# Extra TensorE matmuls in the loop of layer 0

## The diff under test

A helper sends matmuls of the identity with the projection weights into WIDE; nothing reads the products. Two of 512 columns stand ahead of the turn of y, one of 256 columns between that turn and the up projection, and one of 512 columns between the turn of the attention output and its projection. The last one first waits until VectorE has taken the projected x out of WIDE.

```diff
@@ -504,6 +504,13 @@
                 pe.wait_ge(S["y1_ready"], k + 1)
                 nc.tensor.transpose(PB, Y1[:], IDF[:]).then_inc(S["y1t_ps"], 1)
 
+            def keep_busy(k, evacuated, widths):
+
+                need(pe, "h_ready", k)
+                need(pe, "qkvb_ev", evacuated)
+                for width in widths:
+                    nc.tensor.matmul(WIDE[:, 0:width], IDF[:], WQKVB[:, 0:width], start=True, stop=True)
+
             def ffn_up(k, evacuated):
                 pe.wait_ge(S["y1t_ev"], k + 1)
                 need(pe, "h_ready", k)
@@ -572,7 +579,9 @@
                 if has(1):
                     scores(i + 1, 0)
                 if has(-6):
+                    keep_busy(i - 6, evacuated, (512, 512))
                     turn_y1(i - 6)
+                    keep_busy(i - 6, evacuated, (256,))
                     ffn_up(i - 6, evacuated)
                     ffn_gate(i - 6)
                 if has(1) and g == 3:
@@ -601,6 +610,10 @@
                     project_x(i + (8 if g == 3 else 7))
                 if has(-5):
                     turn_attention(i - 5)
+                if has(-6):
+                    need(pe, "qkvb_ev", i + (9 if g == 3 else 8) if g > 0 and proj else 0)
+                    keep_busy(i - 5, evacuated, (512,))
+                if has(-5):
                     output_projection(i - 5)
 
             def last_front(pe):
```

## The computation

```python
# layer 0, attention, for q, k, v of shape (batch, head, token, 8)
dist2 = q_norm2 + k_norm2_t - 2.0 * qk
denom = jnp.maximum((1.0 - q_norm2) * (1.0 - k_norm2_t), EPS)
cosh_arg = jnp.maximum(1.0 + 2.0 * dist2 / denom, 1.0 + EPS)
dist = jnp.arccosh(cosh_arg) / (sqrt_c + EPS)
attn = jax.nn.softmax(-dist / math.sqrt(HEAD_DIM), axis=-1)
out = jnp.einsum('bhls,bhsd->bhld', attn, v)
out = out.transpose(0, 2, 1, 3).reshape(B, L, D) @ Wo.T + bo
out = out + (query @ Wb.T + bb)
...
x = _layernorm(x + out)
# layer 0, feed-forward, hidden size 384
gate = jnp.einsum('bsd,hd->bsh', x, wg)
up = jnp.einsum('bsd,hd->bsh', x, wu)
x = _layernorm(x + jnp.einsum('bsh,dh->bsd', jax.nn.silu(gate) * up, wd))
```

## Baseline

| quantity | before |
|---|---|
| time, median of 3 runs | 1672.51 us (1668.58 to 1673.36) |
| profiled execution, its own time | 1673.53 us |
| profiled execution, span | 1671.3 us |
| TensorE matmuls busy | 1082.6 us, 65% |
| VectorE busy | 1293.2 us, 77% |
| ScalarE busy | 1149.3 us, 69% |
| mean granted TensorE clock | 0.732 of full speed |
| from 200 to 1000 us: ScalarE busy | 744.1 of 800 us |
| from 200 to 1000 us: VectorE busy | 706.5 of 800 us |

### Its profile

The page is one execution under the profiler, slowest core; times in us unless marked ns, Lnnn a source line. Parts: engine busy times, 40 slices in busy tenths (PEclk is TensorE's granted clock), DMA queues, the critical chain, the costliest instruction groups (busy, mean ns, idle before and its releaser), DMA issues. The chain is left out here.

```text
span 1671.3 us, 13101 instructions
## 1 busy us (share of the span) xinstructions
PE 1082.6 (65%) x3638; PEld 472.4 (28%) x3638; DVE 1293.2 (77%) x2234; ACT 1149.3 (69%) x876; POOL 460.4 (28%) x460
## 2 busy tenths in 40 slices
PE   2345555667657656766676566565218988889797
PEld 1011112222223222222222222223114453454544
DVE  5987788899889898889989878834776858878611
ACT  1589999899899899899989999972103333233221
POOL 3223223214114113213312311101543524524400
PEclk8566577667666766776766767676658989999999
DMA  1788998898898978987988899670000000000000
GB/s 43 174 183 173 186 182 175 173 187 163 175 187 179 182 163 178 194 164 165 190 175 171 174 188 180 133 172 0 0 0 0 1 0 13 0 13 0 0 13 13
DMA packets 120902, 194.97 MB, mean 117 GB/s; under 512 B 75616, under 2 KB 86624, under 8 KB 104416
## 3 DMA queue, kind: packets, MB, share of 16 engines
q0 software_dynamic: 18432, 134.23, 40.1%
q1 hardware_dynamic: 102368, 59.56, 15.9%
HBM read 40.39 MB, written 2.36 MB: 26 GB/s over the span
## 5 line engine op out<-in xcount | busy, mean ns | idle before, releaser
L1379 DVE SCALAR_TENSOR_TENSOR u<-scores,u 128x1024 f32<-128x1024 f32 x256 | 301.3, 1219 | 60.3 <-PE scores L463 57.8
L475 PE MATMUL bc_pv<-w,v_group 128*9 128x512 f32 x1024 | 253.9, 677 | 44.5 <-ACT w L830 44.5
L463 PE MATMUL scores<-op_qk 64*128 64x512 bf16 x512 | 185.7, 482 | 109.4 <-DVE u L1379 99.2
L830 ACT ACTIVATE w<-w,curvature_sb 128x2048 f32<-128x2048 f32 x128 | 245.8, 1991 | 0.4
L1360 DVE TENSOR_SCALAR u<-recip_q_bc,recip_k 128x512 f32<-128x512 f32 x512 | 217.7, 488 | 34.1 <-DMA v<-u 33.4
L824 ACT ACTIVATE w<-v 128x2048 f32<-128x2048 f32 x128 | 235.1, 1900 | 3.0 <-DMA v<-u 2.7
L699 PE MATMUL scores<-u,qk_rows 128*128 128x512 f32 x512 | 221.6, 595 | 0.0
L1092 POOL DMA_DIRECT2D v<-u x128 | 113.3, 888 | 368.9 <-ACT u L805 271.4
L1388 DVE SCALAR_TENSOR_TENSOR v<-u 128x2048 f32<-128x2048 f32 x64 | 149.4, 2338 | 0.3 <-issue 0.3
L808 ACT ACTIVATE v<-v 128x2048 f32<-128x2048 f32 x64 | 120.5, 1900 | 20.4 <-DVE v L1388 20.3
L699 PEld LDWEIGHTS scores<-u,qk_rows 128*128 128x128 f32 x512 | 98.0, 192 | 124.2 <-issue 122.7
(11 more groups left out here) (268 smaller groups left out, 1863.6 us busy)
## 6 DMA issues: line engine op xcount, KB each, us to landing
v<-u POOLq DMA_DIRECT2D x128, 1024.0 KB, 10.5
recip_q_bc<-recip_q_rows SPq DMA_DIRECT2D x128, 256.0 KB, 3.6
op_qk<-qk_rows SPq DMA_TRANSPOSE x128, 3.8
qk_rows<-in_h SPq DMA_DIRECT2D x2, 1024.0 KB
out_x<-x_res SPq DMA_DIRECT2D x8, 256.0 KB, 2.4
x_in<-in_x SPq DMA_DIRECT2D x24, 64.0 KB, 3.2
qk_rows<-in_w SPq DMA_DIRECT2D x3, 256.0 KB
u<-in_x SPq DMA_DIRECT2D x8, 64.0 KB, 2.1
```

What stands on the lines that cost most here:

```text
L463: ins = nc.tensor.matmul(SC[half][:, c, :], operands(n, p)[64 * e:64 * e + 64, 1, kt * P:(kt + 1) * P], operands(n, p)[64 * e:64 * e + 64, ...
L475: ins = nc.tensor.matmul(BCPV[32 * j:32 * j + HD + 1, :], VG[:, kt, j, :], W[:, j, kt * SEQ:(kt + 1) * SEQ], start=(kt == 0), stop=(kt == ...
L830: nc.scalar.activation(W[:, j, :], W[:, j, :], ACT.Exp, scale=NEGS2 if j in TWO_ROOTS else NEGS).then_inc(S["e_done"], 1)
L1379: nc.vector.scalar_tensor_tensor(u, SC[half][:].rearrange("p a b -> p (a b)"), 0.0, u, ALU.max, ALU.mult).then_inc(S["u_done"], 1)
```

## Expected

ScalarE was taken as busiest in layer 0's loop. The faster clock nearly repays the matmuls; 0 to 0.5 us more per step, some 7 us over 27 steps, gave 1680 us, range 1648 to 1706 us.

## On the chip

Change in run time: -1.3%.

The kernel after takes 1649.96 us (median of four runs, 1649.14 to 1653.05), against 1672.93 us for the kernel before, measured beside it. The ratio is 0.9871, with a 95% interval from 0.9849 to 0.9893: 1.3% faster. The profiled execution has a span of 1646.9 us at a mean granted clock of 0.773; before it was 1671.3 us at 0.732.

The account below looks back on a forecast made before the run.

Parts of the forecast that it names:

- What bounds the loop: Layer 0 loop: ScalarE busiest; its wait TensorE can shorten, for the weighted sums, is 37.5 us in 800 us.
- The cost of the matmul ahead of the output projection: 512 columns after the projected x leaves WIDE: 2.5 us in three steps of four, about 1.3 us hidden.
- The cost of the pair: Two matmuls of 512 columns ahead of the turn of y: about 3.2 us, against an average pause of 3.0 us.
- the sum: One step added up from the emptied WIDE, 792.4 us, to the gate's end: 803.0 us, against 802.60 us before.
- The step that failed: Between the turn of y and up: 1.4 us for VectorE's copy, with the matmul of 256 columns inside it.
- The forecast cost from VectorE's stall: VectorE's instruction list was to stall for the later turn of y; no separate size given.
- the first kind: Steps without a projection of x: the matmul ahead of the output projection is hidden, ScalarE gains up to 1.5 us.
- The other side: TensorE at full clock nearly all step, half of ScalarE's wait gone: 1650 us; faster by over 0.3% had chance 0.36.

## Looking back

### Why the prediction was wrong

The prediction named 1680 us with a range from 1648 to 1706 us and gave a slower kernel the better chance. Measured were 1649.96 us against 1672.93 us, 1.3% faster. The direction was wrong, and the time lies close to the lower end of the range.

**The main cause of the outcome.** Two matmuls of 512 columns in the pause ahead of the turn of y make TensorE run the up and gate projections at or near 2.4 GHz: in the whole change a piece of them (the trace lists each matmul as two) takes 307 and 281 ns in place of 448 and 421 ns. The stretch from the start of up to the end of gate shrinks from 2.93 to 1.69 us a step, ScalarE's wait for the weighted sums behind it from 37.5 to 11.6 us in 800 us, and over all of layer 0 from 48.0 to 20.7 us. Three kernels show it. With this pair alone the time was 1654.88 us, 0.9883 of before, with pieces of 341 and 326 ns. With all the matmuls in place but 16 or 32 columns wide it was 0.9993 of before, with pieces of 448 and 421 ns. With no added matmul and the turn of y held back by an idle wait it was 1.0031 of before. In the step looked at below, the granted clock was 0.50 from 784 to 802 us in the kernel before and 1.00 from 783.4 to 785.1 us in the kernel after; six gate pieces took 1.49 us and 0.83 us. The Trainium skill, page "TensorE: Matmul & The Clock Gate", section "What's actually happening", describes two rates of the array, 1.2 GHz by default and 2.4 GHz when the engine has been busy. The trace agrees, with its granted clocks of 0.50 and 1.00.

**What bounds the loop: right.** The prediction said that ScalarE is the busiest engine and that the wait of it which TensorE can shorten is the one for the weighted sums. ScalarE's busy time from 200 to 1000 us rose from 744.1 to 765.5 us, and that wait is where most of the time came from: 25.9 us less of it in these 800 us.

**The cost of the matmul ahead of the output projection: mis-sized.** The prediction gave it 2.5 us, of which 1.3 us hidden. It took 2.08 us in the step looked at, and VectorE, which takes the projection's result, waited 0.27 us for it there. With this matmul alone VectorE waited 2.4 us in 800 us and the kernel was no slower (1669.95 us, 0.997 of before). Beside the pair it delays the turn of y: leaving it out (1647.67 us) brings the turn from 1.28 to 0.52 us after y.

**The cost of the pair: right in one step, and by luck.** The prediction added up one step of the loop, and the same step of the kernel after can be held against it. Expected for the pair were 3.2 us, and it took 3.18 us; the turn came 1.82 us after y (780.99 to 782.81 us), and the sum had 1.8 us. The price behind it was misread: the 1.62 us that the sum called a matmul of 512 columns at full clock was one of mixed speed, its first piece 0.77 us and its second 1.06 us, partly side by side. At full clock a piece takes 592 ns and a matmul of two pieces 1.0 to 1.2 us; at half clock a piece takes 1061 ns and a matmul 1.9 to 2.1 us. The pair too ran at mixed speed in that step, at 0.50 up to 781.9 us. Over the 23 steps it took 3.48 us on average, and the turn came 1.28 us after y. So the filler still runs largely at half clock, 1038 ns a piece on average, and what follows it is fast.

**The step that failed.** The sum kept 1.4 us between the turn of y and the up projection, for VectorE's copy of the turned y, as in the kernel before, and so came to an end of gate 0.4 us later. In that step of the kernel after, 0.39 us passed there. The rest of the sum holds nearly: 7.32 us from the emptied WIDE to the turn, 7.2 forecast, where scores of 1.89 us (about 1.0 forecast) and a shorter matmul ahead of the output projection offset each other; up and gate 1.60 us, 1.7 forecast. That pause of 1.3 us in the kernel before had not been the copy, which takes 0.28 us. VectorE was busy with a scaling of 1.67 us that stands ahead of the copy in its list, and a turn that comes later finds it done. The kernel with the idle wait shows this by itself: 1.82 us more delay on average, and the pause fell from 1.54 to 0.38 us. So about 1.2 us of a delay is free here. In the kernel after the pause fell to 0.84 us on average, with the matmul of 256 columns inside it, and the gate ended 0.65 us earlier in that step and 0.82 us earlier on average.

**What the sum left out.** It ended at the gate projection. The weighted sums behind it gain too: 676 to 606 ns a piece, or 3.96 to 3.61 us for sixteen in that step. From y to the table load ahead of ScalarE's logarithms the mean fell by 1.19 us, of which only 0.82 us lies before the end of gate. The forecast cost from VectorE's stall was small: it waits 10.9 us in 800 us for the turned y, while its wait for scores fell from 37.5 to 14.1 us. The prediction also set the steps apart, with a gain of up to 1.5 us where no projection of x comes ahead and a loss of 0 to 0.5 us elsewhere. In the five steps of the first kind the table load comes 1.0 us earlier, and in the others, on average, 1.2 us earlier: the loss isn't there.

**The other side: right in time, wrong in its condition.** The prediction priced the faster outcome at 1650 us, if TensorE stayed at full clock through nearly the whole step. It doesn't: the mean clock from 200 to 1000 us rose only from 0.68 to 0.74, and the output projection's pieces still take 455 ns. It was enough that the clock is up between the turn of y and the weighted sums. Longer matmuls lost everything again: with a pair twice as long the mean clock of the whole execution was 0.779, no lower than the 0.773 of the change, and the time 1679.27 us, 1.0028 of before.

What stays open: whether the matmul ahead of the output projection costs or brings anything in time beside the pair (0.984 without it, 0.9871 with it, intervals overlapping), and why it brings 0.3% alone. How the gain divides between the projections and the weighted sums was worked out from the traces and not tried.

### What to carry to other kernels

In this kernel matmuls that nobody reads paid where they filled a pause just ahead of a short chain on TensorE for which the bounding engine waits, and where they ended not long after the pause; twice as many lost it all. To judge them, look at the durations of the instructions behind them, not at the mean clock. Before adding up what a delay costs, ask of every pause behind it what the engine that ends it was doing: where that engine was still busy with other work, as VectorE with its scaling here, a later arrival is partly free. Then count to the instruction on which the bounding engine waits, not to the one before it.

### What the runs showed of the hardware

The instructions behind the filler speed up and the filler itself mostly doesn't: over 800 us its pieces of 512 columns took 1038 ns on average, near the 1061 ns of half clock, while the gate pieces of 128 columns right behind took 281 ns, near the 275 ns of full clock. Narrow matmuls in the same places, 182 pieces in 800 us, left the granted clock from 200 to 1000 us at 0.68, as before. A single wide matmul ahead of the output projection left it at 0.68 too, and two ahead of the turn of y raised it to 0.75 (0.74 in the whole change). In the step shown the granted clock was 0.50 from 779.8 to 781.9 us, while the pair ran, and 1.00 from 782.6 us on, just ahead of the turn of y; the runs don't tell how much of the difference between one and two matmuls is the place and how much the second matmul.
